# W_out product as three fp32r products, value bias moved behind attention, head weights split on GpSimd

**Profile.** How to read it: one execution, slowest core, us unless ns; L and a number is a source line. 1 busy time by engine, 2 the same in 40 slices (tenths; PEclk the granted TensorE clock), 3 DMA queues, 4 the chain that set the end, 5 groups by cost and what they waited for, 6 DMA issues and landing times.

```text
span 177.3 us, 4530 instructions; the slowest of 8 cores (173.6 to 177.3 us)
## 1 busy us (share of the span) xinstructions
PE 161.2 (91%) x1163; PEld 135.8 (77%) x1163; DVE 131.5 (74%) x397; ACT 109.6 (62%) x377; POOL 37.7 (21%) x55
## 2 busy tenths in 40 slices
PE   5779999859999999999999999999899999999860
PEld 2239999749998888879878787888787889787640
DVE  1287978998999645567975687389949996679963
ACT  3324457576998735995444724777664797967900
POOL 0000005991000000130232145114331242011112
PEclk9965999978999999999999999999999999999996
DMA  4999991000000000000000000000000001000111
GB/s 137 227 308 274 226 326 63 0 0 0 6 0 6 0 0 0 0 4 0 4 0 4 0 2 0 2 4 2 4 2 25 8 0 37 0 21 12 59 35 59
DMA packets 4600, 8.23 MB, mean 46 GB/s; under 512 B 416, under 2 KB 2784, under 8 KB 4448
## 3 DMA queue, kind: packets, MB, share of 16 engines
q1 hardware_dynamic: 4208, 7.73, 14.8%
q10 hardware_dynamic: 368, 0.20, 0.6%
HBM read 6.89 MB, written 1.05 MB: 45 GB/s over the span
## 4 chain that ended last, share of the span: by engine, by line
PE 70%; DVE 13%; issue 8%; DMA 4%; ACT 1%; DVEq 1%; POOLq 0%; ACTq 0%
PE psum L487 16%; PE psum L475 9%; PE psum L432 4%; PE psum L522 4%; PE psum L434 4%; PE psum L433 4%; DMA const<-consts 4%; PE psum L594 3%; DVE e L822 2%; PE psum L506 2%; PE psum L614 2%; PE psum L622 2%; PE psum L550 2%; PE psum L531 2%; PE psum L582 2%
## 5 line engine op out<-in xcount | busy, mean ns | idle before, releaser
L487 PE MATMUL psum<-wout,em_all 128*128 128x258 f32 x128 | 30.1, 382 | 0.0
L771 ACT ACTIVATE e_all<-psum,nb 128x128 f32<-128x128 f32 x64 | 22.6, 382 | 6.9 <-DVE nb L1023 5.1
L1110 POOL TENSOR_TENSOR rstd<-ve,neg_half 128x1 f32<-128x1 f32 x24 | 14.1, 587 | 59.8 <-DVE ve L971 59.7
L487 PEld LDWEIGHTS psum<-wout,em_all 128*128 128x128 f32 x128 | 23.5, 190 | 3.4
L432 PE MATMUL psum<-w_hi,xt_lo 128*128 128x344 f32 x48 | 17.4, 364 | 2.4 <-DVE xt_lo L827 1.4
L663 ACT ACTIVATE wh<-psum 128x344 f32<-128x344 f32 x24 | 11.0, 466 | 10.4 <-PE psum L434 10.4
L475 PE MATMUL psum<-p1t,wh 128*128 128x128 f32 x128 | 16.8, 282 | 0.2 <-ACT p1t L677 0.2
L475 PEld LDWEIGHTS psum<-p1t,wh 128*128 128x128 f32 x128 | 16.1, 198 | 0.5 <-issue 0.4
L433 PE MATMUL psum<-w_lo,xt_hi 128*128 128x344 f32 x48 | 16.4, 342 | 0.0
L434 PE MATMUL psum<-w_hi,xt_hi 128*128 128x344 f32 x48 | 16.4, 341 | 0.0
L670 ACT ACTIVATE e<-e,nm 128x128 f32<-128x128 f32 x32 | 12.6, 406 | 5.6 <-DVE nm L915 5.6
(11 more groups left out here) (128 smaller groups left out, 398.5 us busy)
## 6 DMA issues: line engine op xcount, KB each, us to landing
em_all<-w_heads SPq DMA_DIRECT2D x4, 256.0 KB, 6.8
wout<-w_out SPq DMA_DIRECT2D x1, 1024.0 KB, 12.3
xn<-x SPq DMA_DIRECT2D x1, 1024.0 KB, 15.9
out<-fin SPq DMA_DIRECT2D x8, 128.0 KB, 1.8
xt<-x_t SPq DMA_DIRECT2D x1, 768.0 KB, 9.2
ffn_w<-w_ffn SPq DMA_DIRECT2D x1, 768.0 KB, 14.9
gt<-w_attn SPq DMA_DIRECT2D x2, 256.0 KB, 12.3
row<-rows SPq DMA_DIRECT2D x1, 384.0 KB, 13.8
```

Source lines behind the costliest of these rows:

```text
L487: last = mm(dst, em[g % R_EM][:, t, :], wout[:, t, :], start=(t == 0), stop=(t == HT - 1))
L771: last = activation(e3[g % R_E3][:, i, :], tile(f"sc{r}", g)[:, t * N:(t + 1) * N], ACT.Exp, bias=nb3[g][:, i:i + 1], accum_out=sum3[g][:, ...
L1110: P.tensor_tensor(rstd[i][g][:, :], ve[i][g][:, :], neg_half[:, :], ALU.pow).then_inc(s_rstd[i], 1)
```

**Old kernel.**

| | before |
|---|---|
| time, median of 3 runs | 179.73 us (179.43 to 180.17) |
| the profiled execution's own time | 179.1 us |
| its span | 177.3 us (cores: 173.6 to 177.3) |
| PE busy | 161.2 us (91%) |
| PEld busy | 135.8 us (77%) |
| DVE busy | 131.5 us (74%) |
| ACT busy | 109.6 us (62%) |
| POOL busy | 37.7 us (21%) |
| chain that ended last | PE 70%, DVE 13%, issue 8%, DMA 4% |
| W_out product, L487 | 128 records, 30.1 us busy |
| granted TensorE clock, by core | 0.963 to 0.994 |

**Task.**

```python
def gat_heads(x, W, a):                       # W: [H, F, O]
    Wh = einsum('bnf,hfo->bhno', x, W)
    e = f1[:, :, :, None] + f2[:, :, None, :] # f1, f2: Wh times the halves of a
    e = where(adj > 0, leaky_relu(e), -1e9)
    return softmax(e) @ Wh
h = elu(gat_heads(x, W_heads, a_heads))       # 4 heads side by side: 1024 features
out = elu(gat_heads(h, W_out, a_out))         # W_out: 1024 x 256
y = relu(out @ w1 + b1) @ w2 + b2 + out
x = layernorm(x + layernorm(y) * gamma + beta)
q, k, v = (split_heads(x @ W.T + b) for W, b in ((Wq, bq), (Wk, bk), (Wv, bv)))
s = where(adj == 0, -inf, q @ k.T * scale)    # 8 heads of 32
x = layernorm(x + (softmax(s) @ v) @ Wo.T + bo)
```

**Change tried.** The ELU result is split in a high part (ScalarE, `h_hi`) and a low part (VectorE, `h_lo`), W_out likewise in quarters, and each of its products becomes three in fp32r. The low parts of W_heads move from VectorE to GpSimd, and the first pass of a feature product needs only the high parts; what selects the rows of a_heads now comes in the same load as those rows, and the masks of the second layer are made later. The values leave PSUM on ScalarE without their bias; the bias times Wo is computed once and added to bo. x comes in four loads (1, 1, 2 and 4 graphs), W_out lands in the buffer of the second copy of x, which is loaded behind it. Some rings become shorter, the places of all steps and all banks are new.

```diff
+        ("features0", (4, 9, 10, 16, 30, 32, 62, 64)),
+        ("features1", (5, 12, 13, 21, 22, 28, 29, 58)),
+        ("features2", (6, 7, 14, 15, 20, 36, 38, 45)),
...
-        ("x_hi", (0, 1, 7, 8, 9, 20, 22, 28)),
...
+        ("x_hi", (0, 3, 8, 10, 20, 22, 29, 51)),
...
-        ("fold_out", (15, 16, 42, 43)),
...
+        ("fold_out", (14, 20, 40, 41)),
...
-    ("spread_a", 0): 14,
-    ("features0", 0): 5,
+    ("spread_a", 0): 9,
+    ("features0", 0): 4,
+    ("features1", 0): 3,
+    ("features2", 0): 7,
...
-        R_XT, R_WH, R_E1, R_P1T, R_EM, R_E2, R_P2T, R_GAT = 5, 5, 3, 2, 3, 3, 2, 4
-        R_GT, R_HID, R_Y1, R_X1T, R_QK, R_V, R_E3, R_P3T, R_AT, R_Y3, R_FIN = 2, 2, 4, 2, 2, 3, 3, 2, 2, 3, 3
...
+        R_HT = 2
+        R_XT, R_WH, R_E1, R_P1T, R_EM, R_E2, R_P2T, R_GAT = 3, 4, 3, 2, 2, 3, 2, 4
+        R_GT, R_HID, R_Y1, R_X1T, R_QK, R_V, R_E3, R_P3T, R_AT, R_Y3, R_FIN = 2, 2, 4, 2, 2, 2, 3, 2, 2, 2, 2
...
+        ht_hi, ht_lo = ring("ht_hi", R_HT, [128, HT, N], fp32r), ring("ht_lo", R_HT, [128, HT, N], fp32r)
...
+        wout_in = xn[:, :, :]
...
-            sp.dma_start(xt[:, 0:2, :, :], x_t0).then_inc(s_xt[0], 16)
...
+            load_x(0)
             for h in range(GH):
                 sp.dma_start(w_in[:, h, :, :], w_heads[h]).then_inc(s_win[h], 16)
-            sp.dma_start(xt[:, 2:, :, :], x_t1).then_inc(s_xt[1], 16)
-            sp.dma_start(wout[:, :, 0:F], w_out).then_inc(s_wout, 16)
+                if h == 1:
+                    load_x(1)
+            load_x(2)
+            load_x(3)
+            sp.dma_start(wout_in, w_out).then_inc(s_wout, 16)
...
+            sp.wait_ge(s_woutlo, 4)
+            sp.wait_ge(s_foldout, 4)
             sp.dma_start(xn[:, :, :], x).then_inc(s_xn, 16)
...
-                pe.wait_ge(s_xsplit, g + 1)
+                heads = -(-min((c + 1) * CW, HF) // F)
+                pe.wait_ge(s_xhi, g + 1)
                 if g == 0:
-
-                    pe.wait_ge(s_wlo, -(-min((c + 1) * CW, HF) // F))
+                    pe.wait_ge(s_whi, heads)
                     if c == CH - 1:
                         pe.wait_ge(s_fold, 1)
                 dst = take(f"wh{c}", g)
                 cols = slice(c * CW, (c + 1) * CW)
                 hi, lo = xt_hi[g % R_XT], xt_lo[g % R_XT]
                 for k in range(KT):
-                    mm(dst[:, 0:CW], lo[:, k, :], w_hi[:, k, cols], start=(k == 0), stop=False)
-                    mm(dst[:, 0:CW], hi[:, k, :], w_lo[:, k, cols], start=False, stop=False)
-                    last = mm(dst[:, 0:CW], hi[:, k, :], w_hi[:, k, cols], start=False, stop=(k == KT - 1))
+                    mm(dst[:, 0:CW], hi[:, k, :], w_hi[:, k, cols], start=(k == 0), stop=False)
+                pe.wait_ge(s_xsplit, g + 1)
+                for k in range(KT):
+                    mm(dst[:, 0:CW], lo[:, k, :], w_hi[:, k, cols], start=False, stop=False)
+                if g == 0:
+                    pe.wait_ge(s_wlo, heads)
+                for k in range(KT):
+                    last = mm(dst[:, 0:CW], hi[:, k, :], w_lo[:, k, cols], start=False, stop=(k == KT - 1))
...
-                    pe.wait_ge(s_wout, 16)
-                    pe.wait_ge(s_foldout, 4)
-                pe.wait_ge(*read_out(f"h{half}", g))
+                    pe.wait_ge(s_woutlo, 4)
+                    pe.wait_ge(s_wouts, 2)
+                pe.wait_ge(s_hlo, 2 * g + half + 1)
                 dst = (tile("wo", g) if half else take("wo", g))[:, 0:F2]
+                hi, lo = ht_hi[g % R_HT], ht_lo[g % R_HT]
                 for t in range(half * HALF, half * HALF + HALF):
-                    last = mm(dst, em[g % R_EM][:, t, :], wout[:, t, :], start=(t == 0), stop=(t == HT - 1))
+                    mm(dst, hi[:, t, :], wout_lo[:, t, :], start=(t == 0), stop=False)
+                    mm(dst, hi[:, t, :], wout_hi[:, t, :], start=False, stop=False)
+                    last = mm(dst, lo[:, t, :], wout_hi[:, t, :], start=False, stop=(t == HT - 1))
...
+            def value_bias(_):
+
+                pe.wait_ge(s_ffn, 16)
+                pe.wait_ge(s_const_in, 16)
+                dst = take("bv", 0)[:, 0:F]
+                for k in range(KT):
+                    last = mm(dst, bvc[:, k:k + 1].to_broadcast([128, 128]), ffn_w[:, 2, k, :], start=(k == 0),
+                              stop=(k == KT - 1))
+                last.then_inc(s_bvmm, 1)
...
                 act.wait_ge(s_htmm, 2 * g + b + 1)
-                wait(act, s_womm, g - R_EM + 1)
+                wait(act, s_hlo, 2 * (g - R_EM + 1))
...
+            def w_out_hi(q):
+                act.wait_ge(s_wout, 16)
+                part = slice(q * HT // 4, (q + 1) * HT // 4)
+                activation(wout_hi[:, part, 0:F], wout_in[:, part, :], ACT.Copy).then_inc(s_wouthi, 1)
+
+            def h_hi(g, b):
+                act.wait_ge(*read_out(f"h{b}", g))
+                wait(act, s_womm, g - R_HT + 1)
+                part = slice(HALF * b, HALF * (b + 1))
+                activation(ht_hi[g % R_HT][:, part, :], em[g % R_EM][:, part, :], ACT.Copy).then_inc(s_hhi, 1)
...
+            def v_out(g):
+                act.wait_ge(s_vmm, g + 1)
+                wait(act, s_atmm, g - R_V + 1)
+                activation(v[g % R_V][:, :], tile("v", g)[:, 0:F], ACT.Copy).then_inc(bank_of("v", g), 1)
...
-            def w_heads_lo(h):
-                dve.wait_ge(s_whi, h + 1)
-                V.tensor_tensor(w_lo[:, :, h * F:(h + 1) * F], w_in[:, h, :, :],
-                                w_hi[:, :, h * F:(h + 1) * F].bitcast(fp32), ALU.subtract).then_inc(s_wlo, 1)
...
             def masks(_):
+
+                dve.wait_ge(s_adj, 16)
+                link(V.tensor_copy(adj_f[:, :], adj_i[:, :]))
+                link(V.tensor_scalar(gat_mask[:, :], adj_f[:, :], 0.0, MASKED, ALU.is_le, ALU.mult))
+
+            def late_masks(_):
 
                 dve.wait_ge(s_const_in, 16)
                 V.tensor_copy(ident_bf[:, :], ident).then_inc(s_masks, 1)
                 V.tensor_scalar(bqs[:, :], bqc, SCALE, None, ALU.mult).then_inc(s_bqs, 1)
-                dve.wait_ge(s_adj, 16)
-                link(V.tensor_copy(adj_f[:, :], adj_i[:, :]))
-                link(V.tensor_scalar(gat_mask[:, :], adj_f[:, :], 0.0, MASKED, ALU.is_le, ALU.mult))
...
-                dve.wait_ge(s_const_in, 16)
-                V.tensor_copy(pick[:, :], pick_in).then_inc(s_arows, 1)
                 dve.wait_ge(s_a, 16)
-                link(V.tensor_copy(a_rows[:, :], raw_a[:, :]))
-                V.tensor_tensor(a_rows[32:40, :], raw_a[32:40, :], a_rows[32:40, :].bitcast(fp32),
+                link(V.tensor_copy(a_pick[:, :], raw_a[:, :]))
+                V.tensor_tensor(a_pick[32:40, 0:F], raw_a[32:40, 0:F], a_pick[32:40, 0:F].bitcast(fp32),
                                 ALU.subtract).then_inc(s_arows, 1)
...
+            def fold_out_split(_):
+                dve.wait_ge(s_foldout, 4)
+                V.tensor_copy(wout_hi[:, :, F:], folded_out[:, :, :]).then_inc(s_wouts, 1)
+                dve.wait_ge(s_wouts, 1)
+                V.tensor_tensor(wout_lo[:, :, F:], folded_out[:, :, :], wout_hi[:, :, F:].bitcast(fp32),
+                                ALU.subtract).then_inc(s_wouts, 1)
+
+            def w_out_lo(q):
+                part = slice(q * HT // 4, (q + 1) * HT // 4)
+                dve.wait_ge(s_wouthi, q + 1)
+                V.tensor_tensor(wout_lo[:, part, 0:F], wout_in[:, part, :], wout_hi[:, part, 0:F].bitcast(fp32),
+                                ALU.subtract).then_inc(s_woutlo, 1)
+
+            def h_lo(g, b):
+                part = slice(HALF * b, HALF * (b + 1))
+                dve.wait_ge(s_hhi, 2 * g + b + 1)
+                V.tensor_tensor(ht_lo[g % R_HT][:, part, :], em[g % R_EM][:, part, :],
+                                ht_hi[g % R_HT][:, part, :].bitcast(fp32), ALU.subtract).then_inc(s_hlo, 1)
...
+            def bias_sum(_):
+
+                dve.wait_ge(s_bvmm, 1)
+                dve.wait_ge(s_bias, 16)
+                V.tensor_tensor(bias[:, 1, :], tile("bv", 0)[:, 0:F], bias[:, 1, :], ALU.add).then_inc(bank_of("bv", 0), 1)
...
+            def w_heads_lo(h):
+                pool.wait_ge(s_whi, h + 1)
+                P.tensor_tensor(w_lo[:, :, h * F:(h + 1) * F], w_in[:, h, :, :],
+                                w_hi[:, :, h * F:(h + 1) * F].bitcast(fp32), ALU.subtract).then_inc(s_wlo, 1)
...
+                if g == 0:
+                    pool.wait_ge(*read_out("bv", 0))
                 pool.wait_ge(s_x1tmm, g + 1)
                 P.tensor_tensor(x1[g][:, :], x1[g][:, :], bias[:, 1, :], ALU.add).then_inc(s_x1bo, 1)
```

More of the change, by code:

```diff
@@ L12 @@
         ("spread_a", (0, 1, 2, 3)),
[7 rows of a table removed]
-        ("features_out_a", (44, 47, 53, 58, 81, 84, 92, 101)),
-        ("features_out_b", (49, 50, 55, 69, 82, 86, 102, 105)),
[3 rows of a table removed]
[L25 to L30, removed]
[6 rows of a table removed]
```

(166 more changed lines are left out.)

**Estimate beforehand.** TensorE was taken to bound most of the kernel, except the wait before the first head-weight product and VectorE from 32 to 60 us. 179.7 - 3.5 - 3 + 3 gave about 176; predicted 175.5 us, range 170 to 181.

**Effect.** New time over old: 0.9556, so faster.

| | before | changed |
|---|---|---|
| time, median | 179.95 us | 171.75 us (171.24 to 172.45, 4 runs) |
| ratio | 1 | 0.9556 (95%: 0.9504 to 0.9608) |
| spans of the 8 cores in the profiled execution | 173.6 to 177.3 us | 168.8 to 169.9 us |
| granted TensorE clock by core | 0.963 to 0.994 | 0.991 to 1.000 |
| PE busy, and the rest of the span | 161.2, 16.1 us | 154.2, 15.7 us |

The median before holds one execution of 193.02 us in a slower state that programs on all cores fall into now and then; without it the median is 179.73 us, the ratio is worked out without it, and the gain is 8.0 us.

The account below looks back on a forecast made before the run.

Parts of the forecast that it names:

- 3.5 us saved on TensorE: W_out product: three fp32r products about 0.375 us a tile against 0.435, 4 to 5 us over 64 tiles, net about 3.5.
- 3 us from an earlier start: First head-feature product, begun at 13.35 us before, needs only the high parts and fewer masks ahead: 3 us earlier.
- 3 us charged for VectorE: Splits on VectorE, full from 32 to 60 us, lengthen the chain from ELU to product; shorter rings: 3 us lost.
- the extra products of the value bias: On TensorE, the product of the value bias adds four fp32 records, 0.9 us.
- The subtractions: Splitting h and W_out puts 20 subtractions of 128x512 on VectorE, about 0.65 us each, 13 us.

**Why the prediction was right, and where its sum was off.**

The forecast was 175.5 us; measured were 171.75, inside its range, with a gain of 8.0 us over the 179.73 of the kernel before where 4.2 were forecast. The sum had three terms: 3.5 us saved on TensorE, 3 us from an earlier start, 3 us charged for VectorE. The first held, the second was counted by the wrong step, the third was too large, and what the clock gave the slowest core was not in the sum.

**The product on TensorE: right.** Three fp32r products were priced from those of keys and queries, at a net 3.5 us with the extra products of the value bias (about 0.9 us forecast; the page's group of these four shows 1.0). The trace shows 0.36 us a tile against 0.435, 4.8 us over 64 tiles; with the W_out product alone put back to fp32 the kernel took 175.54 us, 3.5 us more by the ratio to the kernel before, 3.8 by the medians. The Trainium skill, FP8 and Floating Point Precision, in the section TensorE Precision Notes, counts four passes for a true fp32 product; by that count an estimate for three passes is 0.75 of it, and the trace does not agree: the measured 0.36 to 0.435 is 0.83.

**The start: right direction, wrong measure.** It was counted by the first product of the head features, and that is 3.7 us earlier (9.63 against 13.35 us). But TensorE waits again for the second and third head, so this is not what is won. What counts is the first step of the first softmax on VectorE: 27.3 us before, 18.8 after, on the slowest cores. The old order had it behind twelve passes of the head features, the new one has it behind four. The kernel before with the changed start alone, in its old order, began it at 26.8 and took 179.64 us, which is no gain. In the new order it sets the end of the kernel: what follows it takes 151.0 to 151.1 us on each of the eight cores of the changed kernel, whenever it begins. With W_out in fp32 the low parts of the head weights, put back on VectorE, moved it from 19.8 to 21.9 us on the slowest core, and the span grew by the same 2.1 (173.9 to 176.0; the times by 2.8, by the ratio). With the three fp32r products the same step back moved it from 18.8 to 22.5, and the kernel took 177.07 us, 4.9 us more by the ratio: the 3.6 us of delay, and 1.3 to 2.2 lost behind it.

**The charge of 3 us for a crowded VectorE: too large.** The subtractions came to 14.4 us (11.8 for h, 2.6 for W_out), as forecast about 13, and VectorE was indeed full from 32 to 60 us (26.92 of 28 us busy). What that cost is read from the kernel with W_out alone back in fp32: TensorE loses the 4.8 us of the cheaper product there, yet the time rises by 3.5 to 3.8 only, and TensorE's idle time falls from 15.5 to 14.3 us in the middle of the eight cores. So the splits cost 1.0 to 1.3 us, not 3. The idle time of the slowest core, 16.1 us before and 15.7 after, does not show this: 3 us won at the start and 3 us lost to VectorE would leave it the same too.

It is tempting to say that the early first softmax lets VectorE carry the splits, as with the low parts on VectorE the three fp32r products are worth only 1.4 us (0.6 by the medians), with them on GpSimd 3.5. The intervals leave room, the difference is 2 us give or take about 1.3, and the traces speak against it. Without the warm-up products (products on ones that only fill waits) the first softmax of the changed kernel began as late as 20.9 us, and nothing more was lost behind it. And with the low parts on VectorE a core that kept its clock (core 2) ran in step with the changed kernel, counted from the first softmax, through the whole crowded stretch; it fell back by 1.4 us in small steps between 73 and 138 us. Why it fell back there stays open.

**What the forecast left out: the clock and the spread of the cores.** Before, two cores had a mean clock above 0.99 and spans of 173.6 and 173.7 us; the middle core after has 169.3. So at the same clock the gain is about 4.3 us, close to the forecast; that the start and the charge, both mis-sized, gave no larger error there is luck. The rest of the 8.0 us comes from the slow cores: the slowest before had a granted clock of 0.56 from 12 to 18 us and 0.79 from 34 to 42, and 161.2 us of TensorE work where the core at 1.00 had 157.8; after, all eight spans lie within 1.1 us. In the changed kernel 3 and 7 warm-up products stand in the waits between the first head features. Without them a core's granted clock stood at 0.50 from 10 to 16 us instead of 1.00, the first softmax began at 19.7 to 20.9 us instead of 17.8 to 18.8, and the kernel took 173.80 us, 1.6 to 2.1 us more. Fillers put into the waits of the kernel before brought core 0 from 0.963 to 0.997 in clock and from 177.3 to 176.2 us in span, and core 4 from 177.1 to 177.0; as they took TensorE's time as well, they do not price the clock there, and how much of the spread was clock and how much late loads was not separated.

**The main cause**, then: in the new order the first softmax begins 8.5 us earlier, and behind it each W_out product is cheaper. The traces split the span of every core at that step:

| kernel | first softmax, slowest core, us | from there to the end, eight cores, us |
|---|---|---|
| before | 27.3 | 148.5 to 150.3 |
| new order, loads and value bias alone | 21.9 | 154.1 to 154.2 |
| with the low parts of the head weights on GpSimd | 19.8 | 154.1 to 154.9 |
| with the three fp32r products, low parts on VectorE | 22.5 | 152.4 to 153.3 |
| changed, with both | 18.8 | 151.0 to 151.1 |
| changed, without ten warm-up products | 20.9 | 150.9 to 151.4 |

The new order begins the first softmax 5.4 us earlier, with 4.1 us more left behind it on the slowest core; the low parts on GpSimd bring it forward by another 2.1 us with W_out in fp32, by 3.6 with the three products; and the three products take about 3 us off what follows. In times: the new order, loads and value bias without the two moves take 177.68 us, 1.7 us less by the ratio; the low parts on GpSimd make it 175.54, another 2.8; the three fp32r products make it 171.75, another 3.5. Taken in the other order the same two are worth 4.9 and 1.4, so they cannot be priced apart. Not tried apart: the value bias, the four loads of x, single entries of the new order; nor the fp32r product in the old order.

**What to carry to other kernels.**

Count an earlier start by the first step of the chain behind it, not by the first instruction of the busiest engine, and check it: split each core's span at that step, and if the rest is the same on all cores, the step sets the end. How full an engine is does not price the work that is put on it: 14.4 us on an engine that was busy for 26 of 28 us in its crowded stretch cost about 1 us here. Compare cores of the same clock before a gain is credited to an edit, as the time is that of the slowest core. And where a saving on one engine is paid on another, test the two moves together and apart.

**What the runs showed of the hardware.**

A small copy on VectorE stood still beside a GpSimd subtraction. In the changed kernel's timeline of all engines:

```profile
12.82 2.50 POOL L1167 TENSOR_TENSOR w_lo<-em_all,w_hi 128x512 fp32r<-128x512 f32 x2 [1.92 <-ACT w_hi L696]
...
14.09 1.27 DVE L939 CAST w_hi<-folded 128x16 fp32r<-128x16 f32 x1
```

The copy of 128x16 took 0.175 us before and 1.27 here; it ends at 15.36, and GpSimd's two subtractions at 15.32. The folds just before it, which read PSUM beside SBUF, kept their 0.42 us. The Trainium skill, SBUF — State Buffer, in the section SBUF: two separate sides, calls the port pair that VectorE and GpSimd share an exclusive lock, held for the whole instruction by the one that starts first; this trace agrees. No run here has the move to GpSimd without that wait, so its price is open.
